# The order of VectorE's work at the start of a unit, and the cast of the row numbers on ScalarE

### What does this kernel compute?

```python
def layer(x, ctx):                       # x, ctx: (64, 128, 256)
    # attention, 16 heads of 16; rope on q and k
    attn = softmax(rope(q) @ rope(k).T * scale)          # q from layernorm(x), k and v from ctx
    x = x + tanh(g_xattn) * ((attn @ v) @ Wo.T + bo)
    h = layernorm(x)
    logits = silu(h @ router_w1) @ router_w2             # 16 experts
    probs = softmax(logits.transpose(0, 2, 1), axis=-1)  # over the 128 tokens of a batch
    weights, idx = top_k(probs, 16)                      # capacity: ceil(S * 2 / E)
    weights = weights / (weights.sum(-1) + 1e-9)
    inp = h[idx]
    out = (silu(inp @ w1) * (inp @ w2)) @ w3             # per expert, 256 -> 512 -> 256
    return x + tanh(g_ffn) * scatter_add(out * weights)
```

### What was edited?

On DVE, `p_low` of steps 0 and 4 moves ahead of `slots_of`; `picks`, `route_gate` and `h_stats` move behind `gate`. The cast of the row numbers leaves DVE and becomes an ACT copy behind `gate_tanh` of the first f-iteration, with a wait for the row sums. The sums themselves stay on DVE.

```diff
--- before.py
+++ after.py
@@ -1147,6 +1147,10 @@
                 need(act, s_y_ps, 4 * (u - 1))
                 high(U[:, u % 2, HI, f, :], u32[:, f % 2, :]).then_inc(s_u_hi, 1)
 
+            def rows_of(u):
+                act.wait_ge(s_sel_sb, u + 1)
+                high(slot_row[:, u % 2, :], slots[:, u % 2, :, 1]).then_inc(s_row_set, 1)
+
             def gate_tanh(u, f):
                 n = 4 * u + f
                 act.wait_ge(s_g_ps, n + 1)
@@ -1196,6 +1200,8 @@
                     if s == 0 and routed(t - 1)[1] == 1:
                         tk_keep(routed(t - 1)[0])
                     gate_tanh(u, f)
+                    if f == 0 and u:
+                        rows_of(u - 1)
                     if f == 0 and u < E:
                         weights(2, u)
                     if f in (1, 2) and u + 1 < E:
@@ -1228,6 +1234,7 @@
                     if s == 7:
                         p_high(t, 2)
             u_high(UNITS - 1, FC - 1)
+            rows_of(UNITS - 1)
 
         @block.vector
         def _(dve):
@@ -1452,8 +1459,6 @@
                                           sel[rows(b), :, b, :].rearrange("p t (w c) -> p t w c", w=2),
                                           AX_X, ALU.add)
                 a.then_inc(s_sel_sb, 1)
-                dve.wait_ge(s_sel_sb, u + 1)
-                dve.tensor_copy(slot_row[:, u % 2, :], slots[:, u % 2, :, 1]).then_inc(s_row_set, 1)
 
             def gate(u, f):
                 dve.wait_ge(s_th_done, 4 * u + f + 1)
@@ -1518,13 +1523,12 @@
                     g, k = routed(t)
                     if previous(u, f)[0] >= 1:
                         weighted(previous(u, f)[0] - 1, previous(u, f)[1])
+                    if s == 0:
+                        p_low(t - 1, 2)
+                    if s == 4:
+                        p_low(t, 0)
                     if f == 0 and u:
                         slots_of(u - 1)
-                    if f == 0 and q + 1 < NQ:
-                        picks(q + 1, i)
-                    if s == 0:
-                        p_low(t - 1, 2)
-                        route_gate(t - 4)
                     if s == 1:
                         x_low(t + 3)
                         x_stats(t + 5)
@@ -1537,8 +1541,6 @@
                         att_out(t - 1)
                     if s == 4:
                         bias_qk(t + 3)
-                        p_low(t, 0)
-                        h_stats(t - 2)
                     if s == 5:
                         logits(t - 4)
                         h_moments(t - 2)
@@ -1548,6 +1550,12 @@
                         routing(g, 0)
 
                     gate(u, f)
+                    if f == 0 and q + 1 < NQ:
+                        picks(q + 1, i)
+                    if s == 0:
+                        route_gate(t - 4)
+                    if s == 4:
+                        h_stats(t - 2)
                     if g is not None:
                         for piece in PIECES[k][s]:
                             if piece:
```

### What does the profiler show before the change?

How to read it: one execution, slowest core, us unless ns; L and a number is a source line. 1 busy time by engine, 2 the same in 40 slices (tenths; PEclk the granted TensorE clock), 3 DMA queues, 4 the chain that set the end, 5 groups by cost and what they waited for, 6 DMA issues and landing times. The chain is left out here.

```text
span 3018.2 us, 62658 instructions
## 1 busy us (share of the span) xinstructions
PE 2790.7 (92%) x21424; PEld 1816.6 (60%) x21424; DVE 1861.9 (62%) x3757; ACT 1554.2 (51%) x3418; POOL 2050.3 (68%) x1994
## 2 busy tenths in 40 slices
PE   5889889999999999999999999999999999999998
PEld 4665556565565655655666556565565666666664
DVE  4887788755665666655556555565655655555554
ACT  5886656544455554544555545455454544444442
POOL 4776677766666766766667666676676767666666
PEclk7989999999999999999999999999999999999999
DMA  4656768655554555545555555455554655555554
GB/s 110 142 117 170 177 171 201 160 123 109 131 118 110 126 123 116 119 107 137 109 118 125 118 123 120 107 118 114 132 119 101 136 123 125 129 125 136 116 137 84
DMA packets 391098, 383.55 MB, mean 127 GB/s; under 512 B 224897, under 2 KB 333441, under 8 KB 390785
## 3 DMA queue, kind: packets, MB, share of 16 engines
q1 hardware_dynamic: 317056, 312.40, 37.3%
q0 software_dynamic: 73728, 67.14, 18.2%
HBM read 228.43 MB, written 100.66 MB: 109 GB/s over the span
## 5 line engine op out<-in xcount | busy, mean ns | idle before, releaser
L45 PE MATMUL bank<-X,W 128*128 128x512 f16 x6144 | 1477.3, 383 | 1.5 <-ACT X L1037 1.5
L625 POOL TENSOR_TENSOR U<-u,U 128x512 f16<-128x512 f32 x512 | 610.3, 1192 | 645.7 <-ACT U L1037 642.6
L636 POOL DMA_INDIRECT out_dram<-Y,slot_row x512 | 822.6, 1607 | 218.3 <-DVE Y L1443 125.0
L45 PEld LDWEIGHTS bank<-X,W 128*128 128x128 f16 x6144 | 582.9, 99 | 582.0 <-issue 27.4
L45 PE MATMUL bank<-W,U 128*128 128x256 f16 x6144 | 789.2, 280 | 2.3 <-DVE Y L1443 1.7
L1460 DVE SCALAR_TENSOR_TENSOR sg<-sg,bank 128x512 f32<-128x512 f32 x512 | 351.0, 685 | 564.8 <-ACT sg L1154 563.3
L1037 ACT ACTIVATE U<-u 128x512 f16<-128x512 f32 x512 | 322.9, 631 | 712.0 <-DVE u L1469 711.9
L45 PEld LDWEIGHTS bank<-W,U 128*128 128x128 f16 x6144 | 609.0, 100 | 123.4 <-DVE Y L1443 2.6
L1154 ACT ACTIVATE sg<-bank 128x512 f32<-128x512 f32 x512 | 305.5, 597 | 341.6 <-PE bank L45 340.5
L1037 ACT ACTIVATE X<-bank 128x512 f16<-128x512 f32 (+1 forms) x513 | 302.4, 595 | 319.0 <-PE bank L890 312.5
L1443 DVE TENSOR_SCALAR Y<-bank,slots 128x256 f32<-128x256 f32 x512 | 246.7, 482 | 349.0 <-PE bank L45 346.3
(11 more groups left out here) (123 smaller groups left out, 2678.0 us busy)
## 6 DMA issues: line engine op xcount, KB each, us to landing
W<-w_split SPq DMA_DIRECT2D x336, 512.0 KB, 4.8
w_raw<-in_w_dram SPq DMA_DIRECT2D x48, 512.0 KB, 4.9
w_split<-W SPq DMA_DIRECT2D x48, 512.0 KB, 3.0
x_in<-in_x_dram SPq DMA_DIRECT2D x64, 128.0 KB, 2.3
c_in<-in_ctx_dram SPq DMA_DIRECT2D x64, 128.0 KB
x_res<-in_x_dram SPq DMA_DIRECT2D x64, 128.0 KB
out_dram<-x SPq DMA_DIRECT2D x64, 128.0 KB, 1.7
out_dram<-Y,slot_row POOLq DMA_INDIRECT x512, 3.8
```

The lines of the kernel that those rows point to most:

```text
L45: mm = eng.matmul(out, stationary(a, k), moving(b, k), start=(first and n == 0), stop=(last and n == len(todo) - 1), skip_group_check=True)
L625: pool.tensor_tensor(U[:, u % 2, LO, f, :], u32[:, f % 2, :], U[:, u % 2, HI, f, :], ALU.subtract).then_inc(s_u_lo, 1)
L636: pool.indirect_dma_start(out=out_rows, out_offset=bass.IndirectOffsetOnAxis(ap=slot_row[:, u % 2, t:t + 1], axis=0), in_=Y[:, t, :], in_o ...
```

### How fast was the old version?

| | |
|---|---|
| time, median of 3 runs | 3019.8 us (3017.79 to 3021.98) |
| the profiled execution's own time | 3019.96 us |
| its span | 3018.2 us |
| PE busy | 2790.7 us, 92% |
| DVE busy | 1861.9 us, 62% |
| ACT busy | 1554.2 us, 51% |
| POOL busy | 2050.3 us, 68% |
| mean granted TensorE clock | 0.956 |

### Did it help?

Faster: a run takes 7.5% less time than it did.

| | before | after |
|---|---|---|
| time, median of 4 runs | 3019.6 us | 2795.2 us (2788.07 to 2798.86) |
| span of the profiled execution | 3018.2 us | 2793.9 us |
| PE busy | 2790.7 us | 2707.6 us |
| span less PE busy | 227.5 us | 86.3 us |
| mean granted TensorE clock | 0.956 | 0.986 |

The time after is 0.9254 of that before, 95% interval 0.9234 to 0.9273: 224.4 us less. The two terms are read from the table: PE stands idle 141.2 us less, and the same matmuls take 83.1 us less because the clock is up.

The account below looks back on a forecast made before the run. The prediction took PE to bound the kernel, mostly idle for the low part of the probabilities. Removing 145 us of waits and some 80 us of clock, about 225 us, gave 2797 us, range 2765 to 2850 us.

Parts of the forecast that it names:

- The two terms: From 300 to 2400 us, the gain of about 225 us is 145 us of waits and some 80 us of clock.
- What bounds the kernel: PE bounds it; from 300 to 2400 us nearly all its idle time is 144.8 us waiting for low probabilities.
- The clock: The step 4 waits also lower the clock, mean grant 0.96 from 300 to 2400 us, costing some 80 us.
- The sum: Pairs before 2400 us fall from 46.7 to 41.8 us, 4.9 us less in some 46 pairs, about 225 us.
- The reason: In step 4, `p_low` can run ahead of the row sums, some 2 us before PE wants the low part.
- The other side: Late picks delay `gated`, or ACT the exponentials: 3.3 us new wait in 48 pairs, about 3030 us; chance 0.02.

### Why was the prediction right, and what it left out?

The forecast was 2797 us (2765 to 2850) and the kernel took 2795.2 us. The kernel's own runs lie between 2788.07 and 2798.86 us, so that it came within 2 us is luck; that it lies well inside the range is not. The main cause of the gain was one that the forecast did not name: GpSimd's addition `rotate_sum` held up the DVE operation that ran beside it, ahead of what PE waited for. With that addition alone moved by a step the kernel took 2868.5 us instead of 3016.0 us.

**What bounds the kernel.** The forecast held that PE bounds the kernel and that its wait for the low part of the probabilities, 144.8 us in 46 places, was nearly all of PE's idle time between 300 and 2400 us. That held: PE's idle time in the whole span fell by 141.2 us, from 227.5 to 86.3 us, and the wait itself to 0.5 us. The forecast had the low part ready some 2 us before PE wants it; in one step 4 looked at it was ready at 1518.99 us and taken at 1520.61 us, 1.6 us later.

**The clock.** The forecast held that the waits also cost TensorE clock, some 80 us. PE's busy time for the same matmuls fell by 83.1 us, and the granted clock from 300 us to the end of the attention rose from 0.96 to 1.00. In the kernel before, PE stood for 3.41 us up to 1529.54 us; the stretch behind it shows 0.56, which is mostly the lower of the two levels (1.2 GHz instead of 2.4 GHz). Stretches of the kernel before (PE busy first, clock third from the end):

```profile
1500.00:1529.50 29.50, 26.13 (x203) 16.98 (x200) 19.60 (x39) 13.89 (x31) 20.97 (x20) 0.98 0.71 169
1529.50:1536.00 6.50, 6.46 (x42) 4.17 (x43) 2.16 (x6) 1.26 (x3) 3.11 (x3) 0.56 0.04 7
```

With GpSimd's addition moved by a step the waits were 1.4 us a pair, and the mean clock from 300 to 2200 us was already 1.00; with the whole change but the cast back on DVE they were 1.9 us, and it was 0.99.

**The sum.** The forecast took a clean pair of units, 41.8 us, put together from two units of the trace that no long cast had disturbed, less the 1.4 us in which PE was idle in one of them, against 46.7 us for the average pair, times 46 pairs. An undisturbed pair after the change takes 41.64 us; over forty pairs the mean fell from 46.9 to 41.9 us. Its two terms, 145 us of waits and 80 us of clock, came out as 141.2 and 83.1 us, and their errors nearly cancel. The method was sound: an average over all units would not have shown what the loop can do, two units that happened to be undisturbed did.

**The reason.** Here the forecast left something out. It put the gain down to `p_low`, the operation for the low part of the probabilities, running ahead of the row sums; the cast of 2.22 us was to it one of several operations that `p_low` would no longer follow. It did not say why a cast that takes 0.17 us elsewhere took 2.22 us there. GpSimd's addition `rotate_sum` (1.84 us) ran in the same step, and the cast did not end before it had ended. In the kernel before, cast and addition met 41 times, and each time the cast ended 0.03 to 0.04 us after the addition; after the change, pick and addition met 45 times, and each time the pick ended 0.56 us after it. In the unit that the forecast took as undisturbed, the cast at 1573.17 us was over before the addition began, and PE's wait was 1.37 us instead of 3.41 us:

```profile
1573.17 0.17 DVE L1456 CAST slot_row<-slots 128x4 uint32<-128x4 f32 x1
...
1574.84 1.85 POOL L573 TENSOR_TENSOR rot_a<-rot_a,rot_b 128x512 f32<-128x512 f32 x1
...
1575.41 0.45 PE L45 MATMUL bank<-V,PT 128*128 128x17 f16 x12 [1.37 <-DVE PT L1284]
```

Other GpSimd operations stretch the cast too: eight more casts of the kernel before took 0.46 to 1.47 us while another one (L625, in one case with L564) ran. Nor did the forecast give a reason for moving the picks, though the cast's move without theirs was worth nothing measurable (3010.8 us): that both left the place ahead of `bias_qk` lay in the change and not in the forecast's argument.

With that one addition moved a step later, and no instruction of DVE moved, the cast was 0.23 us and the kernel took 2868.5 us, 147 us less than the kernel before on that chip (0.9516, 0.9491 to 0.9540). With the cast on ACT and the picks late, but `p_low` left in its place, the kernel took 2825.6 us. With `p_low` alone moved it took 2955.4 us: the wait for the low part was gone, but PE now waited 2.53 us in the step 4 looked at for `bias_qk`, which stood behind cast and pick. So beside the other two moves the place of `p_low` is worth the last 30 us or so, between 2825.6 and 2795.2 us.

The Trainium skill, page "SBUF — State Buffer", section "Who interferes with whom", says that VectorE and GpSimd share one pair of SBUF ports as an exclusive lock: a `cast` can enter a mode that takes the pair, and a `tensor_tensor` with both inputs in SBUF contends with a GpSimd instruction that reads SBUF. The traces agree as to which operations are stretched: the cast (2.22 us for 0.17 us) and the pick (1.54 and 2.74 us for 0.68 us) were stretched beside the addition, while operations with an operand in PSUM kept their 0.68 us. That it is this lock and no other tie between the two engines is the page's statement; the runs show only which operations are held up, by what and how long.

**What the change does with the hold-up.** It does not remove it. It lets the hold-up fall on the pick, behind `gate`, where 1.54 us instead of 0.68 us hardly reaches PE (3.9 us of waiting for picks from 300 to 2200 us). For that all operations that can be held up have to leave the place ahead of `bias_qk`, and both the cast and the pick stood there:

- with the cast alone on ACT, the pick behind it was held up instead (2.74 us), PE still waited 3.34 us, and the kernel took 3010.8 us against 3016.0 us, no difference that can be measured (0.9987, 0.9966 to 1.0009); with the picks and the statistics (`route_gate`, `h_stats`) put behind `gate` as well it took 2825.6 us;
- with the whole change but the cast back on DVE, PE waited 1.9 us at a time for `bias_qk`, whose bank `route_2` writes next, and the kernel took 2898.6 us.

**The other side.** The forecast's way to a slower kernel was that late picks delay `gated` or the gather, or that ACT stands for the row sums. The late pick is real but small: PE waited 3.9 us in five places for a pick between 300 and 2200 us. ACT spent 0.20 us on the cast, and POOL waited for the row numbers 6.1 us in eleven places of the whole span (10.5 us in forty before).

**Left open.** In the record the held-up cast starts 0.34 us before the addition (1525.26 and 1525.60 us) and yet ends after it. Which of the two had really begun first the records do not settle. The whole change with the picks alone left ahead of `gate` was not run, so their share beside the other two moves is not measured.

### What carries over to other kernels?

- When a small operation has two very different durations in one trace (here 0.17 and 2.22 us), find what another engine was running when the long one ended; the end time (1527.48 against 1527.44 us) told more than the start.
- Taking the held-up operation away is worth nothing if the next one behind it can be held up too (3010.8 against 3016.0 us). Look at the whole row of operations between the source of the hold-up and what the bound engine waits for, or move the source itself, which here was a change of one line worth 147 us.
- To forecast a loop with a repeated wait, measure iterations that were undisturbed and multiply; this takes in the clock that the waits cost as well as the waits.

### What was not expected of the hardware?

- A DVE cast of 128x4 elements took 2.22 us beside a GpSimd `tensor_tensor` of 1.84 us, and ended 0.04 us after it; a DVE pick of 128x512 ended 0.56 us after it. DVE operations with one operand in PSUM were not stretched beside the same GpSimd operation: after the change `gate` met it 42 times and took 0.68 us each time.
- A GpSimd operation for which PE never waits in the trace, on an engine that is busy 68% of the span, was worth about 5% of the kernel's time by its place alone (2868.5 against 3016.0 us).
